# Norm pipeline of an eight-core attention and FFN kernel: order of blocks, of the first loads, and of the evictions

## The diff under test

The blocks are worked in the order 0, 4, 1, 5, 2, 3, 6, 7, and the tiles are loaded in that order. Within a block with queries the groups of the down projection go first to keys and values, then to queries. Each down weight has a load, a bias product, and a scaling of its own, and the second load is issued after the third tile of x has landed. Four constants and the router weights are issued first; the other eight follow from SyncE after the eleventh tile of x, and the fifth and sixth tile of x each wait for an earlier one. The weights of the up projections are issued later. ScalarE evicts a down projection one tile later than before, and ahead of the other work of its turn. The up projections run one block or more behind their block, and their places in the loop are changed. The small work on statistics moves from inside VectorE's loop to behind it.

```diff
-NCONST = 12
+NCONST, NLATE = 4, 8
+ORDER = (0, 4, 1, 5, 2, 3, 6, 7)
+TILE = [4 * ORDER[n // 4] + n % 4 for n in range(NT)]
+FIRST = [ORDER.index(b) for b in range(HEAD)]
...
-    def c_turns(b):
-
-        return 0 if b < 0 else 4 * (b + 1) + 4 * min(b + 1, NQB)
+    def c_turns(s):
+
+        return sum(8 if b < NQB else 4 for b in ORDER[:s + 1]) if s >= 0 else 0
+
+    def c_parts(s, j):
+
+        if ORDER[s] >= NQB:
+            return [(False, j)]
+        return [(j >= 2, 2 * (j % 2)), (j >= 2, 2 * (j % 2) + 1)]
...
+        def down_bias(row, w):
+            for cs in range(CC):
+                for dc in range(DC):
+                    m = e.matmul(gb[row][:, cs:cs + 1], w[:, dc, cs * 128:(cs + 1) * 128], b2bf[:, dc:dc + 1],
+                                 start=(dc == 0), stop=(dc == DC - 1))
+            m.then_inc(sem["p_vb"], 1)
+
         nc_ = 0
         for it in range(NT + 4):
             tb, j = divmod(it, 4)
@@ -728,47 +744,47 @@
                     m = e.transpose(tpb[it % 2][:, dc * 128:(dc + 1) * 128], hb_[it % 2][:, dc * 128:(dc + 1) * 128], idbf)
                 m.then_inc(sem["p_tp"], 1)
             if it == 2:
-                e.wait_ge(sem["dWD"], 32)
+                e.wait_ge(sem["dWD0"], 16)
                 e.wait_ge(sem["v_b2"], 1)
-                for row, w in ((0, wdkv), (1, wdq)):
-                    for cs in range(CC):
-                        for dc in range(DC):
-                            m = e.matmul(cb[0][:, 4 * row + cs:4 * row + cs + 1], w[:, dc, cs * 128:(cs + 1) * 128], b2bf[:, dc:dc + 1],
-                                         start=(dc == 0), stop=(dc == DC - 1))
-                m.then_inc(sem["p_vb"], 1)
-            b1 = tb - 1
-            if 0 <= b1 < NBLK:
-                e.wait_ge(sem["a_ht"], 4 * (b1 + 1))
-                for w, on in ((wdkv, True), (wdq, b1 < NQB)):
-                    if not on:
-                        continue
-                    if nc_ == 0:
-                        e.wait_ge(sem["v_gw"], 1)
+                down_bias(0, wdkv)
+            s1 = tb - 1
+            if 0 <= s1 < NBLK:
+                e.wait_ge(sem["a_ht"], 4 * (s1 + 1))
+                for isq, o in c_parts(s1, j):
+                    w = wdq if isq else wdkv
+                    if s1 == 0:
+                        e.wait_ge(sem["v_gw"], 2 if isq else 1)
                     if nc_ >= 4:
                         e.wait_ge(sem["a_c"], nc_ - 3)
                     for dc in range(DC):
-                        m = e.matmul(cb[nc_ % 4], w[:, dc, j * 128:(j + 1) * 128], ht[b1 % 2][:, dc, :], start=(dc == 0), stop=(dc == DC - 1))
+                        m = e.matmul(cb[nc_ % 4], w[:, dc, o * 128:(o + 1) * 128], ht[s1 % 2][:, dc, :], start=(dc == 0), stop=(dc == DC - 1))
                     m.then_inc(sem["p_c"], 1)
                     nc_ += 1
-            b2 = tb - 2
-            if 0 <= b2 < HEAD:
-                e.wait_ge(sem["a_c"], c_turns(b2))
-                if b2 + j == 0:
-                    e.wait_ge(sem["dUA"], 48)
-                if j == 0:
-                    for _ in k_turn(0, b2):
+            if it == 4:
+                e.wait_ge(sem["dWD1"], 16)
+                down_bias(1, wdq)
+            for b in range(HEAD):
+                r = it - 4 * FIRST[b] - 9
+                if r == 0:
+                    if b == 0:
+                        e.wait_ge(sem["dUA"], 48)
+                        e.wait_ge(sem["v_gw"], 2)
+                    e.wait_ge(sem["a_c"], c_turns(FIRST[b] - 1) + 4)
+                    for _ in k_turn(0, b):
                         pass
-                elif j == 1 and b2 < NQB:
-                    for _ in q_turn(0, b2):
+                elif r == 1:
+                    for _ in v_turn(0, b):
                         pass
-                elif j == 2:
-                    for _ in v_turn(0, b2):
+                elif r == 2:
+                    e.wait_ge(sem["a_c"], c_turns(FIRST[b]))
+                    for _ in q_turn(0, b):
                         pass
...
+            if it in (4, 6):
+                row, w = (0, wdkv) if it == 4 else (1, wdq)
+                e.wait_ge(sem["p_vb"], row + 1)
+                e.tensor_copy(vb[:, row * CC:(row + 1) * CC], gb[row][:, 0:CC]).then_inc(*c.up(sem["v_own"]))
+                for dc in range(DC):
+                    m = e.tensor_scalar(w[:, dc, :], w[:, dc, :], g2c[:, dc:dc + 1], None, ALU.mult)
+                m.then_inc(sem["v_gw"], 1)
...
+            for b in range(HEAD):
+                r = it - 4 * FIRST[b] - 12
+                if r == 0:
+                    for _ in k_turn(0, b):
                         pass
-                elif j == 1 and b2 < NQB:
-                    for _ in q_turn(0, b2):
+                elif r == 1:
+                    for _ in v_turn(0, b):
                         pass
-                elif j == 2:
-                    for _ in v_turn(0, b2):
+                elif r == 2:
+                    for _ in q_turn(0, b):
                         pass
-                rest_all()
+                    rest_all()
+                if r == 0:
+                    rest_all()
+        e.wait_ge(sem["dCL"], 16 * NLATE)
+        e.tensor_copy(tokf, tok).then_inc(*c.up(sem["v_own"]))
...
-        for dst, src in ((small, cst["c_small"]), (g2c, g2_in), (b2c, b2_in), (idbf, cst["c_idbf"]), (upper, cst["c_upper"]),
-                         (ones, cst["c_ones"]), (kpad, cst["c_kpad"]), (before, cst["c_before"]), (tok, cst["c_tok"]),
-                         (tokhl, cst["c_tokhl"]), (iota, cst["c_iota"]), (posi, pos_in)):
+        for dst, src in ((small, cst["c_small"]), (g2c, g2_in), (b2c, b2_in), (idbf, cst["c_idbf"])):
             e.dma_start(out=dst, in_=src).then_inc(sem["dC"], 16)
         e.dma_start(out=rwb, in_=rw_in.partition_broadcast(128)).then_inc(sem["dRW"], 16)
-        e.dma_start(out=rbc, in_=rb_in.partition_broadcast(128)).then_inc(sem["dRB"], 16)
         e.wait_ge(sem["dC"], 16 * NCONST)
         nc_ = 0
-        for it in range(NT + 6):
-            if it == 2:
+        for it in range(NT + 7):
+            if it == 5:
                 for dst, src in ((ctab, cst["c_ctab"]), (stab, cst["c_stab"])):
                     e.dma_start(out=dst, in_=src).then_inc(sem["dTB"], 16)
 
+            s1, j = divmod(it - 7, 4)
+            if 0 <= s1 < NBLK:
+                b = ORDER[s1]
+                for isq, o in c_parts(s1, j):
+                    if s1 == 0:
+                        e.wait_ge(sem["v_gw"], 2 if isq else 1)
+                    e.wait_ge(sem["p_c"], nc_ + 1)
+                    col = CC + o if isq else o
+                    e.activation((cq if isq else ckv)[:, o, b * 512:(b + 1) * 512], cb[nc_ % 4], AF.Identity, bias=vb[:, col:col + 1]).then_inc(sem["a_c"], 1)
+                    nc_ += 1
...
+            if it == NT + 1:
...
+            elif it >= 4:
+                e.wait_ge(sem[f"dX{it - 4}"], 16)
+            n = TILE[it]
+            e.dma_start(out=xb[it % 6], in_=x_in[n * 128:(n + 1) * 128, :]).then_inc(sem[f"dX{it % 6}"], 16)
+            if it == 10:
+                for dst, src in ((upper, cst["c_upper"]), (ones, cst["c_ones"]), (kpad, cst["c_kpad"]), (before, cst["c_before"]),
+                                 (tok, cst["c_tok"]), (tokhl, cst["c_tokhl"]), (iota, cst["c_iota"]), (posi, pos_in)):
+                    e.dma_start(out=dst, in_=src).then_inc(sem["dCL"], 16)
+                e.dma_start(out=rbc, in_=rb_in.partition_broadcast(128)).then_inc(sem["dRB"], 16)
...
-        for dst, src in ((wdkv, wdkv_t), (wdq, wdq_t)):
-            e.dma_start(out=dst, in_=src.rearrange("(c p) o -> p c o", p=128)).then_inc(sem["dWD"], 16)
-        for p in range(2):
+        for n, (dst, src) in enumerate(((wdkv, wdkv_t), (wdq, wdq_t))):
+            if n:
+                e.wait_ge(sem["dX2"], 16)
+            e.dma_start(out=dst, in_=src.rearrange("(c p) o -> p c o", p=128)).then_inc(sem[f"dWD{n}"], 16)
+
+        def up_weights(p):
...
+            n = TILE[it]
+            if it == 4:
+                up_weights(0)
...
+        up_weights(1)
```

More of the change, by code:

```diff
@@ L1352, in vector_prog @@
         e.tensor_copy(b2bf, b2c).then_inc(sem["v_b2"], 1)
-        e.tensor_copy(tokf, tok).then_inc(*c.up(sem["v_own"]))
         for it in range(NT + 4):
[L1356 to L1364, removed]
+            if it in (4, 6):
[5 more added lines that the diff above has]
+                m.then_inc(sem["v_gw"], 1)
             if it < NT:
-                x = xb[it % 6]
+                x, k = xb[it % 6], TILE[it]
                 e.wait_ge(sem[f"dX{it % 6}"], 16 * (it // 6 + 1))
@@ L1372, in vector_prog @@
                 own()
-                e.bn_aggr(mv[:, it, :], bn[:, it % 2, :]).then_inc(sem["v_mv"], 1)
+                e.bn_aggr(mv[:, k, :], bn[:, it % 2, :]).then_inc(sem["v_mv"], 1)
                 e.wait_ge(sem["v_mv"], it + 1)
@@ L1378, in vector_prog @@
                     e.wait_ge(sem["v_w"], it)
```

(76 more changed lines are left out.)

## What the kernel has to compute

```python
xn = layernorm(x)                                  # x: (4, 4096, 1024)
h = layernorm(xn) * ln_scale + ln_bias
c_q, c_kv = h @ w_down_q.T, h @ w_down_kv.T        # 512 wide
q, k, v = c_q @ w_up_q.T, c_kv @ w_up_k.T, c_kv @ w_up_v.T   # 16 heads of 64
s = softmax(rope(q) @ rope(k).T / 8) @ v @ w_out.T + xn
weights = xn @ router_w + router_b                 # 511 tokens of 4096 go through the FFN part
f = scatter(ffn(xn[sel], pos[sel], mask[sel, sel]) * weights[sel]) + xn * (1 - sel)
y = x + s * silu(f)
```

## Baseline

| | us |
|---|---|
| median of 3 runs | 1472.58 (1469.29 to 1473.32) |
| the profiled execution, its time | 1470.26 |
| its span, slowest core | 1468.6 |
| TensorE busy | 1262.1 (86%) |
| ScalarE busy | 1197.5 (82%) |
| VectorE busy | 862.2 (59%) |

### One profiled run, no edit

How to read it: one execution, slowest core, us unless ns; L and a number is a source line. 1 busy time by engine, 2 the same in 40 slices (tenths; PEclk the granted TensorE clock), 3 DMA queues, 4 the chain that set the end, 5 groups by cost and what they waited for, 6 DMA issues and landing times.

```text
span 1468.6 us, 39735 instructions; the slowest of 8 cores (1452.0 to 1468.6 us)
## 1 busy us (share of the span) xinstructions
PE 1262.1 (86%) x14115; PEld 711.5 (48%) x14115; DVE 862.2 (59%) x1856; ACT 1197.5 (82%) x1313; POOL 149.2 (10%) x179
## 2 busy tenths in 40 slices
PE   0698887897688588998889989999998999968997
PEld 0354354543356344554446645555554555534553
DVE  1878478666745377755784477448545565273334
ACT  0788787886677598998899989999998999977881
POOL 2101000013223300000001001001001000111000
PEclk9999999898899799999999999999999999977999
DMA  9634531018457633226136526255345341234667
GB/s 189 189 116 124 73 65 37 27 45 165 134 158 160 145 55 62 53 41 98 37 95 104 100 52 85 55 90 71 66 73 79 65 62 20 63 130 155 195 191 237
DMA packets 145356, 145.37 MB, mean 99 GB/s; under 512 B 74253, under 2 KB 116237, under 8 KB 144752
## 3 DMA queue, kind: packets, MB, share of 16 engines
q0 software_dynamic: 77920, 51.01, 23.8%
q1 hardware_dynamic: 65040, 88.75, 20.3%
q10 hardware_dynamic: 2208, 3.06, 0.8%
HBM read 136.77 MB, written 46.79 MB: 125 GB/s over the span
## 4 chain that ended last, share of the span: by engine, by line
PE 55%; DVE 19%; issue 10%; ACT 7%; DMA 5%; SPq 1%; DVEq 1%; ACTq 1%; another core or an unknown queue 0%; POOL 0%; POOLq 0%
PE PS L796 15%; PE PA L811 6%; PE PB L811 6%; ACT pt L1605 5%; PE PG L704 5%; PE PG L689 4%; PE PG L490 3%; PE PG L454 3%; PE PG L433 3%; DVE r_q L837 2%; DMA mt_scr<-FA 2%; PE PS L750 2%; PE PG L598 2%; DMA FA<-rw 2%; PE PG L443 1%
## 5 line engine op out<-in xcount | busy, mean ns | idle before, releaser
L1605 ACT ACTIVATE pt<-PS 128x1024 bf16<-128x1024 f32 x1024 | 1013.2, 1027 | 168.6 <-PE PS L796 123.9
L796 PE MATMUL PS<-qt,kt 64*128 64x512 bf16 x2048 | 414.4, 399 | 52.5 <-ACT pt L1605 47.1
L811 PEld LDWEIGHTS PA<-vt,pt 128*128 128x128 bf16 x4096 | 244.1, 100 | 218.6 <-issue 90.5
L811 PE MATMUL PA<-vt,pt 128*128 128x65 bf16 x4096 | 300.5, 197 | 18.1 <-DVE oq L906 18.1
L811 PE MATMUL PB<-vt,pt 128*128 128x65 bf16 x4096 | 298.3, 196 | 3.1 <-issue 2.5
L811 PEld LDWEIGHTS PB<-vt,pt 128*128 128x128 bf16 x4096 | 199.8, 99 | 4.6 <-issue 2.6
L796 PEld LDWEIGHTS PS<-qt,kt 64*128 64x128 bf16 x2048 | 102.9, 93 | 125.4 <-issue 75.8
L837 DVE CAST r_q<-PG 128x512 bf16<-128x512 f32 x112 | 77.3, 690 | 115.0 <-PE PG L433 48.4
L433 PE MATMUL PG<-ckv,wk 128*128 128x512 bf16 x256 | 80.0, 398 | 9.0 <-DVE r_q L837 7.3
L454 PE MATMUL PG<-wv,ckv 128*128 128x128 bf16 x1024 | 80.9, 224 | 0.4 <-issue 0.3
L704 PE MATMUL PG<-FA 128*128 128x512 bf16 x256 | 78.6, 388 | 2.8 <-DVE FA L1267 2.8
(11 more groups left out here) (240 smaller groups left out, 1454.6 us busy)
## 6 DMA issues: line engine op xcount, KB each, us to landing
FA<-x SPq DMA_DIRECT2D x32, 512.0 KB, 3.7
bb<-x SPq DMA_DIRECT2D x32, 256.0 KB
sg_scr<-bb SPq DMA_DIRECT2D x32, 256.0 KB
a_scr<-bb SPq DMA_DIRECT2D x32, 256.0 KB
mt_scr<-FA SPq DMA_DIRECT2D x32, 256.0 KB
FA<-fw POOLq DMA_DIRECT2D x32, 256.0 KB, 4.7
FA<-fw POOLq DMA_DIRECT2D x8, 1024.0 KB, 8.9
FA<-sg_scr SPq DMA_DIRECT2D x16, 512.0 KB, 4.5
```

The source lines that it names most:

```text
L796: m = e.matmul(sb_[:, h * 512:(h + 1) * 512], kt[64 * h:64 * h + 64, p % 2, kc * 128:(kc + 1) * 128], qt[64 * h:64 * h + 64, p % 2, qb * 5 ...
L811: m = e.matmul((PA, PB)[h][:, c * 128:c * 128 + 65], pt[:, i % RING, h * 512 + c * 128:h * 512 + (c + 1) * 128], vt[:, p % 2, kc, h * VW:h ...
L1605: e.activation(pt[:, i % RING, :], s_bank(i), AF.Exp, scale=0.125).then_inc(sem["a_ex"], 1)
```

## A guess before measuring

Before attention, the router weights' wait until 32.5 us and then the 142.5 us norm pipeline were taken as the bounds; 14 + 2 + 3 - 1 = 18 us off 1472.6 gave 1454 us, range 1442 to 1465.

## Timing with the edit

Run time went down by 1.2%.

The changed kernel took 1457.96 us (median of 4 runs, 1455.77 to 1458.57), where the kernel before took 1472.95 us in the same comparison: 15.0 us less by the medians. The ratio is 0.9884, with a 95% interval from 0.9854 to 0.9913, which is 13 to 22 us with 17 in the middle. Runs in which one die showed a lower clock than the other are left out of this and of all later ratios.

What follows compares the result with a forecast made beforehand.

Steps and rivals of the forecast that it cites:

- The first load: Before the norm pipeline: router weights issued near 3.5 us, VectorE past its first tile at 17 to 20 us, 14 us earlier.
- The ramp: Before the first down projection at 55.2 us: scaling one weight at a time halves a hold of about 4 us, saving 2.
- The pace: Over the 142.5 us norm pipeline: alternating blocks draws on up to 25 us of idle TensorE, taken as 3 us saved.
- The end: End of the stretch before attention: evictions one tile later and VectorE work behind the loop cost about 1 us.
- The saving passes through whole: From the attention's start on: it starts on a finished pipeline as before, so all 18 us should reach the end.
- The other side: Before attention: late first tile, start gains only 3 us; RoPE makes VectorE the bound, costing 8; 1478 us; chance of slower 0.03.

## Review

### Why the prediction was right in its time and wrong in two of its terms

The prediction was 1454 us, from a saving of 18 us: 14 at the start, 2 in the ramp, 3 by the pace, less 1 at the end. The kernel took 1457.96 us, and the traces show 16.7 us at the start of the attention. The time lay within the range of 1442 to 1465 us, but two errors of 7 to 9 us with opposite signs stand behind that, the ramp and the pace, and a third of about 5 us in the attention. That they nearly cancel is luck.

**Main cause.** The kernel is faster because VectorE gets past its first tile 12.7 us earlier (18.2 in place of 30.9 us) and because blocks with and without queries overlap, which takes 10 us off the last 23 tiles (87.9 in place of 97.9 us). Each was undone alone: with twelve constants ahead of the router weights again the attention started 12.7 us later and the kernel was 12.4 us slower than changed; with the blocks in their old order the attention started 8.9 us later and the kernel was 10.8 us slower. The change gave 7.3 us of this back in the ramp.

**The first load.** Forecast: the router weights issued near 3.5 us, the first tile past VectorE at 17 to 20 us, 14 us gained. Measured: issued at 2.96 us, landed after 14.90 us instead of 22.89, first product at 18.2 us, 12.7 us gained. By the medians of the eight cores the issue comes 6.3 us earlier and the landing 12.7 us earlier, so about half is the earlier issue on ScalarE's queue and the rest the shorter transfer (14.7 in place of 21.8 us); in both kernels the first product starts 0.1 us after the landing. The Trainium skill, page "DMA: Bandwidth & Descriptors", section "Issuing engines are not separate DMA queues", says that transfers started by different engines run on the same 16 DMA engines and interleave. The trace agrees: with the eight small loads put back ahead of them the same 512 KB took 22.4 us again, and the query weight, when it was issued at once, took 8 us longer and landed no earlier. Whether the small loads themselves take that time, or the later start beside other loads, isn't separated.

**The ramp.** This step failed in its sign. The ramp is the stretch from the first tile to the ninth, in which the first block is finished and its down projection begins. The prediction said that scaling one weight at a time takes half of the 4 us off the chain. It looked at VectorE's work alone and not at what the diff puts ahead of it in TensorE's program: the bias product of the query weight stands behind the first two groups of the down projection, 16 matmuls of which the trace has 15, 6.01 us in all. Twelve of these start 0.43 us apart, where later ones start 0.22 us apart; at the later pace they would take about 2.5 us less, an estimate from these two spacings. VectorE can't scale before that product and can't go on with the next tile before it has scaled, so it stood still for 7.96 us (6.5 to 8.1 us over the cores), in place of 1.7 us for its bias products before. The eight tiles after the first took 37.1 us instead of 29.8. With that product moved ahead of the two groups, and nothing else changed, the wait fell to 1.7 us on the slowest core and to 0.7 to 2.9 us over all, the eight tiles took 31.2 us, and the attention started at 153.4 us in place of 158.9. The Trainium skill, page "PSUM — Partial Sum Buffer", section "Engine vs sequencer instructions", says that matmuls start and complete in program order, while the queues of the other engines are strictly first in, first out; both halves of this wait are that rule, and the trace agrees: the product began at 44.56 us, behind the matmuls that had begun at 38.72 us, and VectorE's copy of it ended at 45.77 us, ahead of the next tile's statistics at 47.79 us.

**The pace.** This is the term that was mis-sized: 3 us forecast, 10 measured, of which the order of the blocks is worth 8 to 9. The prediction read the 25 us of idle TensorE rightly, and then cut the gain down because ScalarE was busy for over 80%, each tile passes four engines in turn, and the buffers hold two blocks. The changed kernel runs ScalarE at 91% over the same tiles, so 80% was no ceiling, and two blocks are enough for one to be projected while the other is normalised. VectorE now takes four tiles in 12 us and the next four in 18, where it took 18 for each while queries passed.

**The end.** The later eviction and VectorE's work behind the loop were priced at 1 us lost; from VectorE's last product to the attention the changed kernel takes 15.7 us, where it took 17.0. With the evictions put back a tile earlier that stretch took 15.6 us, so their place shows no cost; the attention started 0.6 us later, but the first tile had been 0.8 us later already.

**The saving passes through whole.** Mostly true, but not all. Between steps 10 and 22 of the attention six cores lose 4 to 9 us, because the copies of the up weights into bfloat16 fill the DMA engines (a share of 0.87 to 1.02 from 170 to 180 us on the slowest core, whose gap starts at 178.6 us) while, as is inferred, TensorE needs more of its program. The copies are issued about 12 us before the attention now, behind three weight loads, where they were issued 15 us before it; the last of them lands 19 to 25 us into the attention, where it landed 14 to 19 us into it. On the slowest core the stop of 4.97 us cost 6.7 us over these steps; the granted clock of TensorE was 0.55 in the 5 us in which it went on. With the copies held back until step 20 the gap was gone on all eight cores, those steps took 13.3 us as before, and the ratio was 0.9857 instead of 0.9884, with intervals that overlap. The Trainium skill, page "Runtime: NRT & Kernel Launch", section "Instruction fetch mechanics", says that each engine's program is fetched in blocks of 16 KiB by a DMA queue of its own while the previous block runs. The trace agrees: on all six cores TensorE went on 1.1 to 1.5 us after a 16 KB packet had ended, and on the two cores without the gap the packet had ended before the instruction's turn.

**The other side.** The way to 1478 us was a late first tile and VectorE made the bound by three turns of RoPE in a short block. Neither happened: VectorE began on the first tile between 12.7 and 15.9 us, before the router weights landed (16.2 to 20.1 us), and from 55 to 143 us VectorE was busy for 88% while TensorE was for 96%.

### What to carry to other kernels

Read for each engine what the new program order puts ahead of the instruction that another engine waits for; a split that shortens one engine's work can place its producer behind a long group on the other. Look for stretches that are bound by different engines and try them interleaved: here a double buffer that holds one block of each was enough, and a second engine's busy share of 80% was no bound on the gain. Where an engine stops with no wait in the middle of like instructions, look for bulk copies at that time and try them later: held back, they cost nothing here.

### What the runs showed of the hardware that was not expected

- A bulk copy between DRAM buffers stopped an engine that has nothing to do with it: TensorE stood still for up to 7.2 us in the middle of four matmuls without a wait, at the same instruction on six of eight cores, and on none with the copies held back.
- The first down projections ran at the lower of TensorE's two clock levels, though the view prints a granted clock of 1.00 for them. The rows below are of the slowest core after; the weight loads show when each matmul has its turn. From 38.7 to 43.8 us the matmuls of 128x512 start 0.43 us apart, and from 44.1 us on 0.22 us apart (eight in 1.73 us). The trace's record of the clock begins at 44.0 us, so the 1.00 ahead of it stands for no record. From 54.2 to 57.6 us the record has 0.50, and the same matmuls start 0.43 us apart again, so 0.43 us is the pace at 1.2 GHz and 0.22 us that at 2.4 GHz. On all cores of the kernel before and of the changed kernel the first step of 0.22 us comes within 0.3 us of the start of the record. Ahead of the first of these matmuls the engine had been busy for 1.0 of 2.7 us, ahead of the fall at 54.2 us for 0.69 of 4.2 us. With the bias product moved ahead of the two groups no core has this second low stretch; what that alone gave isn't separated.

```profile
39.15 0.15 PEld L760 LDWEIGHTS PS<-FA 128*128 128x128 bf16 x1 [0.28 <-issue]
39.58 0.15 PEld L760 LDWEIGHTS PS<-FA 128*128 128x128 bf16 x1 [0.28 <-issue]
...
54.96 0.15 PEld L760 LDWEIGHTS PS<-FA 128*128 128x128 bf16 x1 [0.28 <-issue]
55.38 0.15 PEld L760 LDWEIGHTS PS<-FA 128*128 128x128 bf16 x1 [0.28 <-issue]
...
80.11 1.73 PE PA L760 x8
```

```profile
38.70:43.80 5.10, 5.08 (x12) 1.76 (x12) 0.00 (x0) 0.52 (x1) 0.00 (x0) 1.00 1.08 343
50.00:54.20 4.20, 0.69 (x10) 0.60 (x11) 3.92 (x8) 4.11 (x8) 1.01 (x2) 1.00 0.11 39
54.20:57.60 3.40, 3.40 (x10) 1.18 (x9) 3.12 (x7) 3.31 (x7) 0.03 (x1) 0.50 0.49 154
```

- Issuing the 1 MB query weight some 8 us later cost nothing: the load took 8 us less (26.4 and 27.6 us from issue to landing in place of 34.5 and 36.0).
